# A spectral block on one core: folding mirrored columns before the row transform

### What is the reference?

```python
def _L0_conv_ref(x, w_h, b_h, w_l, b_l, w_f, b_f, gamma, beta):
    ...
    f = jnp.fft.fft2(xc, axes=(-2, -1))
    f = jnp.fft.fftshift(f, axes=(-2, -1))
    amp = jnp.abs(f)
    phase = jnp.angle(f)
    ...
    gate_h = jax.nn.sigmoid(jnp.einsum('bhwc,cd->bhwd', amp, w_h) + b_h)
    gate_l = jax.nn.sigmoid(jnp.einsum('bhwc,cd->bhwd', amp, w_l) + b_l)
    mod_amp = amp * gate_h + amp * gate_l
    rec = lax.complex(mod_amp * jnp.cos(phase), mod_amp * jnp.sin(phase))
    ...
    spatial = jnp.real(jnp.fft.ifft2(rec, axes=(-2, -1)))
    ...
    conv = lax.conv_general_dilated(spatial, w_f, window_strides=(1, 1), padding='SAME', dimension_numbers=('NHWC', 'HWIO', 'NHWC')) + b_f
    fused = jax.nn.swish(conv)
    y = fused + x
    mean = jnp.mean(y, axis=-1, keepdims=True)
    var = jnp.var(y, axis=-1, keepdims=True)
    y = (y - mean) * lax.rsqrt(var + LN_EPS)
    return y * gamma + beta
```

### What does the change do?

The host lays out x with the second half of W mirrored. GpSimd forms, tile by tile, the difference and the sum of each column and its mirror; for the next image it does so between its other work of the convolution stage, for the first one at the start. The row transform multiplies sums and differences separately, 64 output rows each, into the two halves of the PSUM partitions. Real and imaginary part of the column transform then need one matmul each, with a stacked cosine and sine matrix. The input tiles are loaded as soon as the columns that lie in their place have been read, in another order. ScalarE squares both parts in one instruction, VectorE copies both in one, and four groups are in flight instead of two. The two edge rows are done ahead of the groups instead of behind them.

```diff
+TILE_ORDER = (0, 1, 2, 3, 7, 6, 5, 4)
...
-                sp.dma_start(xt[:, t, :, :], src).then_inc(x_in[t], 16)
+                sp.dma_start(xt[:, t].rearrange("p (o k) w -> p o (k w)", o=4), src).then_inc(x_in[t], 16)
...
-                with sp.Fori(0, 6) as k:
+                def next_tile(n):
+                    seen = sp.snap(b * UNITS + 8 * (n + 1))
+                    sp.wait_ge(s_mm, seen)
+                    sp.sem_inc(waited)
+                    x_tile(b + 1, TILE_ORDER[n])
+                for k in range(7):
+                    if not last:
+                        for n in (0, 1) if k == 0 else (k + 1,):
+                            next_tile(n)
...
-                for t in range(8):
-                    pe.wait_ge(x_in[t], b * 16 + 16)
+                for n, t in enumerate(TILE_ORDER):
+                    pe.wait_ge(folded, b * 16 + (2 * n + 2))
+                    odd = first_odd if n == 0 else xt[:, TILE_ORDER[n - 1], :, HALF:]
                     for j in range(4):
-                        pe.wait_ge(y_free[j], b * 8 + (t + 1))
+                        pe.wait_ge(y_free[j], b * 8 + (n + 1))
                         for c in range(4):
-                            mm = pe.matmul(ps[:, 3 + j, c * P:(c + 1) * P], xt[:, t, j, c * P:(c + 1) * P], dft_h[:, :],
-                                           start=True, stop=True)
+                            out = ps[:, 3 + j, c * P:(c + 1) * P]
+                            pe.matmul(out[0:HALF], xt[:, t, 4 * j + c, 0:HALF], dft_h[:, :], start=True, stop=True)
+                            mm = pe.matmul(out[HALF:P], odd[:, 4 * j + c, :], dft_o[:, :], start=True, stop=True)
...
-                with pe.Fori(0, GROUPS // 2) as q:
-                    for s in range(2):
-                        pe.wait_ge(re_ready[s], b * 8 + q + 1)
-                        pe.wait_ge(im_ready[s], b * 8 + q + 1)
-                        y_re = rowspec[:, ds(q * 8 + s * 4, 4), :]
-                        y_im = rowspec[:, ds(q * 8 + s * 4 + HALF, 4), :]
-                        out_re = ps[:, 2 * s, :].rearrange("p (r c) -> p r c", r=4)
-                        out_im = ps[:, 2 * s + 1, :].rearrange("p (r c) -> p r c", r=4)
-                        pe.matmul(out_re, cosm[:, :], y_re, start=True, stop=False)
-                        pe.matmul(out_im, cosm[:, :], y_im, start=True, stop=False)
-                        pe.matmul(out_re, sinm[:, :], y_im, start=False, stop=True)
-                        pe.matmul(out_im, nsinm[:, :], y_re, start=False, stop=True).then_inc(f_mm[s], 1)
                 pe.wait_ge(ysum_done, b * PARTS + 1)
-                for n, (w, row) in enumerate(((cosm, 0), (nsinm, 0), (sinm, HALF), (cosm, HALF))):
-                    mm = pe.matmul(ps[:, 4, n * P:(n + 1) * P], w[:, :], rowspec[:, row, :], start=True, stop=True)
-                mm.then_inc(edge_mm, 1)
-                for s in range(2):
-                    pe.wait_ge(amp_ready[s], b * 8 + 9)
-                    pe.wait_ge(re_ready[s], b * 8 + 9)
-                    pe.wait_ge(im_ready[s], b * 8 + 9)
+                for n, (w, half, row) in enumerate(((fold_re, HALF, 0), (fold_im, HALF, HALF), (fold_re, 0, 0), (fold_im, 0, HALF))):
+                    mm = pe.matmul(edge_ps[:, n * P:(n + 1) * P], w[half:half + HALF, :], rowspec[half:half + HALF, row, :],
+                                   start=True, stop=True)
+                mm.then_inc(f_mm, 1)
+                for g in range(GROUPS):
+                    if g == 3:
+                        pe.wait_ge(spec_ready, b * G17 + 1)
+                    if g >= 4:
+                        pe.wait_ge(spec_ready, b * G17 + (g - 2))
+                    bank = 2 * (g % 4)
+                    for k, w in enumerate((fold_re, fold_im)):
+                        mm = pe.matmul(ps[:, bank + k, :].rearrange("p (r c) -> p r c", r=4), w[:, :],
+                                       rowspec[:, k * HALF + 4 * g:k * HALF + 4 * g + 4, :], start=True, stop=True)
+                    mm.then_inc(f_mm, 1)
...
-                with act.Fori(0, GROUPS // 2) as q:
-                    for s in range(2):
-                        act.wait_ge(f_mm[s], b * 8 + q + 1)
-                        act.activation(spec[:, ds(q * 8 + s * 4, 4), :],
-                                       ps[:, 2 * s, :].rearrange("p (r c) -> p r c", r=4), ACT.Copy)
-                        act.activation(work[:, 2 * s, :], ps[:, 2 * s, :], ACT.Square).then_inc(re_ready[s], 1)
-                        act.wait_ge(ss_ready[s], b * 8 + q + 1)
-                        act.activation(spec[:, ds(q * 8 + s * 4 + 2 * HALF, 4), :],
-                                       work[:, 4 + s, :].rearrange("p (r c) -> p r c", r=4),
-                                       ACT.Sqrt).then_inc(amp_ready[s], 1)
-                act.wait_ge(edge_mm, b + 1)
-                act.activation(work[:, 6, :], ps[:, 4, :], ACT.Square).then_inc(edge_sq, 1)
-                act.wait_ge(edge_ss, b + 1)
-                act.activation(edge_amp[:, :, :], work[:, 7, 0:256].rearrange("p (r c) -> p r c", r=2),
-                               ACT.Sqrt).then_inc(edge_amp_ready, 1)
...
+                def squares(g):
+                    act.wait_ge(f_mm, b * G17 + (g + 2))
+                    if g >= 2:
+                        act.wait_ge(ss_ready, b * G17 + g)
+                    s, bank = 2 * (g % 2), 2 * (g % 4)
+                    act.activation(work[:, s:s + 2, :], ps[:, bank:bank + 2, :], ACT.Square).then_inc(sq_ready, 1)
+                def amplitude(g):
+                    act.wait_ge(ss_ready, b * G17 + (g + 2))
+                    act.activation(spec[:, 2 * HALF + 4 * g:2 * HALF + 4 * g + 4, :],
+                                   work[:, 4 + g % 2, :].rearrange("p (r c) -> p r c", r=4), ACT.Sqrt).then_inc(amp_ready, 1)
+                for g in range(GROUPS):
+                    squares(g)
+                    if g == 0:
+                        act.wait_ge(ss_ready, b * G17 + 1)
+                        act.activation(edge_amp[:, :, :], work[:, 7, 0:256].rearrange("p (r c) -> p r c", r=2),
+                                       ACT.Sqrt).then_inc(amp_ready, 1)
+                    if g == 1:
+                        for j in range(4):
+                            act.wait_ge(z_out[j], b * 128 + 1)
+                        act.sem_inc(waited)
+                    if g >= 1:
+                        amplitude(g - 1)
+                amplitude(GROUPS - 1)
...
-                with dve.Fori(0, GROUPS // 2) as q:
-                    for s in range(2):
-                        dve.wait_ge(f_mm[s], b * 8 + q + 1)
-                        im = spec[:, ds(q * 8 + s * 4 + HALF, 4), :]
-                        dve.tensor_copy(im, ps[:, 2 * s + 1, :].rearrange("p (r c) -> p r c", r=4)).then_inc(im_ready[s], 1)
-                        dve.wait_ge(im_ready[s], b * 8 + q + 2)
-                        dve.tensor_tensor(work[:, 2 * s + 1, :].rearrange("p (r c) -> p r c", r=4), im, im,
-                                          ALU.mult).then_inc(im_sq[s], 1)
-                        dve.wait_ge(im_sq[s], b * 8 + q + 1)
-                        dve.wait_ge(re_ready[s], b * 8 + q + 2)
-                        dve.wait_ge(amp_ready[s], b * 8 + q + 1)
-                        dve.scalar_tensor_tensor(out=work[:, 4 + s, :], in0=work[:, 2 * s, :], scalar=TINY,
-                                                 in1=work[:, 2 * s + 1, :], op0=ALU.max, op1=ALU.add).then_inc(ss_ready[s], 1)
...
+                dve.wait_ge(sq_ready, b * G17 + 1)
+                dve.tensor_copy(edge[:, :, :], edge_ps.rearrange("p (r c) -> p r c", r=4)).then_inc(spec_ready, 1)
+                for k, (one, other) in enumerate(((1, 2), (0, 3))):
+                    ins = dve.scalar_tensor_tensor(out=work[:, 7, k * C:(k + 1) * C], in0=work[:, 6, one * C:(one + 1) * C], scalar=TINY,
+                                                   in1=work[:, 6, other * C:(other + 1) * C], op0=ALU.max, op1=ALU.add)
+                ins.then_inc(ss_ready, 1)
+                for g in range(GROUPS):
+                    s, bank = 2 * (g % 2), 2 * (g % 4)
+                    dve.wait_ge(sq_ready, b * G17 + (g + 2))
+                    dve.tensor_copy(spec[:, 0:2 * HALF, :].rearrange("p (k r) c -> p k r c", k=2)[:, :, 4 * g:4 * g + 4, :]
+                                    .rearrange("p k r c -> p k (r c)"), ps[:, bank:bank + 2, :]).then_inc(spec_ready, 1)
+                    if g >= 2:
+                        dve.wait_ge(amp_ready, b * G17 + g)
+                    dve.scalar_tensor_tensor(out=work[:, 4 + g % 2, :], in0=work[:, s, :], scalar=TINY,
+                                             in1=work[:, s + 1, :], op0=ALU.max, op1=ALU.add).then_inc(ss_ready, 1)
...
+            def fold(b, n):
+                t = TILE_ORDER[n]
+                near, far = xt[:, t, :, 0:HALF], xt[:, t, :, HALF:]
```

(96 more changed lines are left out.)

### What did one profiled run look like?

How to read it: one execution, slowest core, us unless ns; L and a number is a source line. 1 busy time by engine, 2 the same in 40 slices (tenths; PEclk the granted TensorE clock), 3 DMA queues, 4 the chain that set the end, 5 groups by cost and what they waited for, 6 DMA issues and landing times.

```text
span 4119.6 us, 94184 instructions
## 1 busy us (share of the span) xinstructions
PE 3796.3 (92%) x31687; PEld 2792.1 (68%) x31687; DVE 3553.2 (86%) x8964; ACT 3161.6 (77%) x5000; POOL 2591.1 (63%) x2713
## 2 busy tenths in 40 slices
PE   7898999898989993999999999999999999999998
PEld 4687578748865881666666666666666666666665
DVE  4877588767867783999999999999999999999997
ACT  4445545553555454999999999999999999999997
POOL 0046105600640264888888888888888888888886
PEclk9999999999999996999999999999999999999999
DMA  2014002400230122111111111111111111111110
GB/s 95 6 60 152 31 12 78 159 1 20 90 138 1 45 91 60 37 41 38 43 41 38 43 41 38 43 41 38 43 41 38 43 41 38 46 38 39 45 38 26
DMA packets 215005, 205.98 MB, mean 50 GB/s; under 512 B 14384, under 2 KB 149296, under 8 KB 214832
## 3 DMA queue, kind: packets, MB, share of 16 engines
q1 hardware_dynamic: 214832, 203.70, 15.2%
HBM read 136.55 MB, written 67.11 MB: 49 GB/s over the span
## 4 chain that ended last, share of the span: by engine, by line
DVE 31%; issue 17%; POOL 10%; DVEq 1%; PE 1%; ACT 1%; POOLq 0%
DVE g_acc L1348 12%; DVE g_ps L1415 5%; POOL g_acc L931 4%; DVE g_z L1433 3%; DVE g_mmat L1405 3%; POOL g_ry L942 3%; POOL g_l L936 3%; DVE g_st L1324 3%; DVE g_mv L1446 1%; DVE g_ygt L1421 1%; DVE g_hi L1382 1%; DVE g_dta L1377 1%; DVE g_mv L1338 1%; DVE g_vx L1367 1%; DVE g_vu L1358 1%
## 5 line engine op out<-in xcount | busy, mean ns | idle before, releaser
L1405 DVE TENSOR_TENSOR g_mmat<-g_emat,g_ps 128x1024 f32<-128x1024 f32 x512 | 620.1, 1212 | 2.5 <-ACT g_emat L1245 2.5
L1245 ACT ACTIVATE g_emat<-g_ps 128x1024 f32<-128x1024 f32 x512 | 496.3, 1021 | 87.4 <-PE g_ps L1090 85.9
L1348 DVE SCALAR_TENSOR_TENSOR g_acc<-g_ps,g_conv_w,g_acc 128x504 f32<-128x504 f32 (+1 forms) x768 | 559.6, 729 | 1.4 <-ACT g_tap L1213 1.4
L931 POOL TENSOR_TENSOR g_acc<-g_acc,g_tap 128x508 f32<-128x508 f32 x384 | 489.2, 1274 | 16.5 <-DVE g_acc L1348 4.4
L668 POOL MEMSET f_s_hi<- 128x192 f32 x4 | 1.0, 258 | 664.3 <-PE f_ps L355 664.3
L1087 PE MATMUL g_ps<-g_rz,g_l 128*128 128x512 f32 x1024 | 392.7, 464 | 0.6 <-ACT g_emat L1245 0.6
L237 PE MATMUL f_ps<-f_s_hi,f_wf_hi 128*128 128x256 f32 x1152 | 360.3, 313 | 4.9 <-DVE f_s_lo L500 4.9
L435 ACT ACTIVATE f_s_hi<-f_ps 128x384 fp32r<-128x384 f32 x256 | 125.7, 491 | 278.5 <-PE f_ps L225 274.1
L238 PE MATMUL f_ps<-f_s_lo,f_wf_hi 128*128 128x256 f32 x1152 | 326.2, 283 | 0.0
L239 PE MATMUL f_ps<-f_s_hi,f_wf_lo 128*128 128x256 f32 x1152 | 325.8, 283 | 0.0
L686 POOL TENSOR_TENSOR f_zout<-f_zout,f_gamma 128x512 f32<-128x512 f32 x128 | 163.9, 1281 | 239.6 <-ACT f_zout L455 239.2
(11 more groups left out here) (194 smaller groups left out, 12111.0 us busy)
## 6 DMA issues: line engine op xcount, KB each, us to landing
f_xt<-in_x_cols SPq DMA_DIRECT2D x32, 1024.0 KB, 10.4
f_xres<-in_x SPq DMA_DIRECT2D x128, 256.0 KB, 2.7
z<-f_zout SPq DMA_DIRECT2D x128, 256.0 KB, 2.0
g_zin<-z SPq DMA_DIRECT2D x128, 256.0 KB, 2.8
g_zres<-z SPq DMA_DIRECT2D x128, 256.0 KB, 2.9
out<-g_outb SPq DMA_DIRECT2D x128, 256.0 KB, 2.0
f_wf_raw<-in_w_f SPq DMA_DIRECT2D x1, 576.0 KB, 7.4
g_wx<-in_in_proj_t SPq DMA_DIRECT2D x1, 192.0 KB, 2.6
```

The lines of the kernel that those rows point to most:

```text
L931: pool.tensor_tensor(acc[:, j, :, 1:], acc[:, j, :, 1:], tap1[:, j, :, 0:P - 1], ALU.add).then_inc(add_p[j], 1)
L1245: act.activation(emat[:, g, :].rearrange("p (b n) -> p b n", b=2), ps[:, D_BANK[g]:D_BANK[g] + 2, :], ACT.Exp).then_inc(e_a[g], 1)
L1348: dve.scalar_tensor_tensor(out=acc[:, j, :, k:], in0=four(ps[:, bank, :])[:, :, 0:P - k], scalar=conv_w[:, j, 3 - k:4 - k], in1=acc[:, j, ...
L1405: dve.tensor_tensor(mmat[:, g, :].rearrange("p (h n) -> p h n", h=HEADS), emat[:, g, :].rearrange("p (h n) -> p h n", h=HEADS), ps[:, CB, ...
```

### How fast was the old version?

| what | us |
|---|---|
| median of three runs (lowest, highest) | 4118.72 (4115.81, 4122.68) |
| the profiled execution's own time | 4121.66 |
| its span | 4119.6 |
| TensorE busy in the span | 3796.3 |
| VectorE busy | 3553.2 |
| ScalarE busy | 3161.6 |
| GpSimd busy | 2591.1 |
| first image, row transform on TensorE: start and length | 26.49, 31.77 |
| second image, row transform on TensorE: start of its first part | 407.25 |

### What did the forecast say?

The prediction took TensorE to bound the column transform before the change and VectorE after it. Its terms, -90 + 12 + 4 - 15 = -89 us, gave 4030 us, range 3995 to 4085.

### What happened to the run time?

The kernel now needs 2.3% less time.

The changed kernel takes 4026.55 us (median of four runs, 4022.25 to 4029.66), the kernel before 4120.7 us on the same chip: a ratio of 0.9766, with a 95% interval of 0.9754 to 0.9779. It is 94 us faster.

The account below looks back on a forecast made before the run.

Parts of the forecast that it names:

- TensorE binds the column transform, and halving its matmuls is the gain: Column transform: VectorE's copies follow after 3.43 us, 1.29 us idle behind TensorE's fourth matmul; halved, TensorE needs 1.7 us.
- After the halving, VectorE needs 2.0 us a group, 32 us an image; -90 us: Column transform: copy 1.22 us, sum of squares 0.69 us, plus gaps; 22.5 us less an image, four times.
- the term: Column transform with halved matmuls: 22.5 us less in each of four images, 90 us in all.
- Two matmuls make the gain: Column transform: two matmuls a group take TensorE 1.7 us, so VectorE becomes the limit at about 2.0 us.
- The row transform with twice as many matmuls of 64 output rows keeps its time: Row transform: halves run side by side, a pair costs one full matmul, and the stage keeps its 31.8 us.
- the strongest way to slower: Row transform: 64-row halves do not overlap, 28 us more an image, +112, about 4142 us; chance of slower 0.10.
- The folds on GpSimd cost 12 us in the convolution and 4 us at the start: GpSimd: folding 41 us an image, mostly hidden; 4 us in each of three convolutions, about 4 in the first image.
- At the start the row transform ends behind the last fold, +4: First image's row transform: nothing hides the folding, so it ends behind the last fold, about 4 us more.
- Loading the tiles earlier removes the residual's wait at the image boundary, -15: Image boundary: earlier loads take away the burst behind the residual's 5.79 us wait; -5 in each of three images.

### Why was the prediction right, and which steps were not?

The predicted 4030 us is 3.5 us from the measured 4026.55. Direction and main cause were right, but two errors of over 20 us cancel, so that it came this close is luck.

- *TensorE binds the column transform, and halving its matmuls is the gain.* Right, and the main cause of the 94 us: with each matmul issued twice in the otherwise unchanged new kernel, a group went back from 1.73 to 3.43 us and the kernel to 4128.9 us, 6 us above the kernel before in the same series (4123.22).
- *After the halving, VectorE needs 2.0 us a group, 32 us an image; -90 us.* VectorE has no idle time left, as forecast, but the size is not right. Its copy and sum last 1.22 and 0.68 us, but the next copy starts 1.73 us after the last, because each instruction starts before the one ahead of it is over. TensorE's two matmuls need 1.72 us, so the two engines are now level. Besides, the 3.7 us by which the column stage was longer than its 16 groups is gone: the gates' first transposes start while it drains, and the edge rows stand ahead of it. Measured for column stage and gates: -113.6 us, 24 more than the term; about 3 us of it, the edge rows' matmuls, only moved to the row transform's side of the cut.
- *Two matmuls make the gain.* The prediction took the new hand-over between the engines (one square and one copy for both parts, four groups in flight) along without pricing it. Without it, in the kernel before with only its two sine matmuls left out, a group still takes 2.52 us, bound by ScalarE's copy, square, wait and root in order; column stage and gates save 63.9 us then, and 113.6 with the new hand-over.
- *The row transform with twice as many matmuls of 64 output rows keeps its time.* Right: the halves start 0.01 us apart, the next pass 0.11 us later, and the first image's row transform takes 32.2 us against 33.6. That these halves might not overlap, the strongest way to slower, did not come.
- *The folds on GpSimd cost 12 us in the convolution and 4 us at the start.* The mechanism is right, the size too small. With the folds cut to one element the kernel took 3999.61 us, so they cost 27 us: about 17 in the first three convolutions, 5.5 at the start, the rest (4.9) in the row transforms. The convolution grew by only 6.5 us, as some 10 went off it again; by the wait that is gone at its end (told below) that is the earlier loads' doing, though no run undid them alone.
- *At the start the row transform ends behind the last fold, +4.* It does: the last fold ends at 60.12 us, TensorE takes up the last tile at 60.17, and its last matmul starts at 63.6 us instead of 58.0, 5.6 us later. But a second limit, almost as late, was missed. While GpSimd folds, VectorE's four small scalings of the convolution weights take 7.5 us instead of 1.2, and TensorE waits for what follows from them: it starts 7.3 us late, and then waits only 0.3 us for the last fold. The Trainium skill (SBUF — State Buffer, section "Who interferes with whom") says that VectorE and GpSimd share a pair of SBUF ports, that `tensor_scalar` in its fast form takes it, and that the second to come waits for the whole instruction of the first. The scalings agree with this: they last 1928 ns each in the mean beside the folds, 856 with the folds cut to one element but for the first difference, and 355 before.
- *Loading the tiles earlier removes the residual's wait at the image boundary, -15.* For the wait that was meant, this step failed. Its transfer became faster, from 7.1 to 2.8 us, but the wait went from 5.79 to 6.62 us, since the load stands in SyncE's queue behind a store that waits for GpSimd, and GpSimd first folds a tile. With the last four loads moved ahead of the stores, VectorE's idle time at that place fell to 1.21 us and the kernel took 4019.66 us. But another wait, which the step had not named, did go: before, VectorE also waited 2.83, 4.09 and 4.53 us at the three boundaries for the load ahead of the last. All waits for the residual input there together fell from 28.7 to 19.9 us, 9 of the 15 that were forecast.

The sum, by the traces: -113.6 for column stage and gates, +7.3 at the start, +5.3 in the row transforms, +2.5 in the inverse transform and +6.5 in the convolution make -92.0. Predicted were -90 and +1 for all that stands beside it; it came to -114 and +22.

### What carries over to other kernels?

Before halving the work of the engine that binds a stage, price what the next engine does in a group and whether its chain is in order. Here halving alone gave 64 us of 114, and the new hand-over, worth 5 us at most by itself, gave the rest. Take the spacing of starts, not the sum of lengths, for the pace of back-to-back instructions on VectorE. Work moved to an idle GpSimd has two prices that its idle time doesn't show: VectorE's instructions that it lengthens, and whatever stands in a queue behind GpSimd's results.

### What did the runs show of the hardware that was not expected?

- VectorE's `tensor_scalar` on 384 float32 elements from SBUF to SBUF took 355 ns alone and 1928 ns in the mean beside GpSimd's folding; a subtraction of 2304 elements went from 2559 to 3580 ns. The profile counts the added time as busy time of VectorE, not as idle time.
- In images 1 and 2 TensorE stands still for some 4 us between row and column transform with no releaser named in the profile (waits of TensorE in the changed kernel, 389 to 431 us: line, cause, total, times, longest):

```profile
PE f_ps L296 <- issue: 4.3, 1, 4.3
```

  Before, the like gap in image 1 was 2.3 us. In images 0 and 3 the column transform follows its row transform without this gap (63.6 to 66.0 and 1150.9 to 1153.1 us, against 424.6 to 430.0). Images 1 and 2 are where the loop over the images goes back to its start. The gap stayed with the folds cut (4.1 us) and with the loads moved (3.6 us). The profile shows instruction transfers in it, and no other transfers (queue, kind: packets, MB, share of 16 engines, 424.6 to 429.2 us):

```profile
q8 instruction: 1, 0.02, 2.3%
q14 instruction: 2, 0.02, 1.3%
```

  In the like stretches of images 0 and 3 (63.6 to 65.3 and 1150.9 to 1152.4 us) there is none. So instructions are loaded where the loop goes back to its start. That TensorE waits for it is likely but not shown: the last of these transfers starts 3.1 us before TensorE goes on.
